# First attention: mask added by VectorE in a fused add-and-minimum instead of by a matmul

### What does this kernel compute?

```python
scores = jnp.einsum('bhqd,bhkd->bhqk', Q, K) / jnp.sqrt(jnp.float32(D_K))   # 16 heads, 256 x 256 each
scores = jnp.where(mask == 0, -jnp.inf, scores)                              # one mask for all batches and heads
attn = jax.nn.softmax(scores, axis=-1)
x = jnp.einsum('bhqk,bhkd->bhqd', attn, V)
```

### What was edited?

The mask is kept in float32. The identity matmul that put it into PSUM is gone, and each score matmul now starts its own PSUM group. VectorE runs, for each tile of 128 x 256, one `tensor_tensor_reduce` that adds the mask to the scores, writes the sum to a new SBUF buffer `masked` (two units deep) and gives the minimum of the row; ScalarE's exponential reads `masked` in place of PSUM. VectorE's copy of the transposes (128 x 512) is made in two of 128 x 256, and the minima of a unit are taken at two places: those of its first head after the second half copy two units earlier, those of its second head after the first half copy one unit earlier. In the setup one copy (the bf16 identity) falls away.

```diff
-        mask_b = sb("mask_b", [P, QT, S], BF16)
-        ident_b = sb("ident_b", [P, P], BF16)
+        mask_f = sb("mask_f", [P, QT, S])
+        masked = sb("masked", [P, 2, 2, QT, S])
...
-                        last = act.activation(pr[:, par, QT * i + t, :], ps_s[:, par, i, t, :], ACT.Exp,
+                        last = act.activation(pr[:, par, QT * i + t, :], masked[:, par, i, t, :], ACT.Exp,
                                               bias=nmx[:, par, QT * i + t:QT * i + t + 1], scale=-1.0)
...
-            def minima(b, u, par):
+            def wait_scores(b, u, i):
 
                 n = b * U + u
                 if not isinstance(b, int) or n >= 2:
-                    dve.wait_ge(pr_ready, 2 * (n - 1))
-                for i in range(2):
-                    rows = slice(QT * i, QT * (i + 1))
-                    dve.wait_ge(s_ps, 2 * n + i + 1)
-                    dve.tensor_reduce(nmx[:, par, rows], ps_s[:, par, i, :, :], AX.X, ALU.min).then_inc(nmx_ready, 1)
+                    dve.wait_ge(pr_ready, 2 * (n - 2) + i + 1)
+                dve.wait_ge(s_ps, 2 * n + i + 1)
+
+            def minima(u, i):
+
+                par = u % 2
+                for t in range(QT):
+                    last = dve.tensor_tensor_reduce(out=masked[:, par, i, t, :], in0=ps_s[:, par, i, t, :], in1=mask_f[:, t, :],
+                                                    scale=1.0, scalar=3e38, op0=ALU.add, op1=ALU.min,
+                                                    accum_out=nmx[:, par, QT * i + t:QT * i + t + 1])
+                last.then_inc(nmx_ready, 1)
...
             def body(b, par, first, last, ahead):
                 for u in range(U):
+                    if not (last and u == U - 1):
+                        wait_scores(b, u + 1, 1)
                     dve.wait_ge(t_ps, 2 * (b * U + u) + 1)
-                    dve.tensor_copy(prT[:, u % 4, 0, :, :], ps_t[:, 0, :, :]).then_inc(prT_dve, 1)
+                    dve.tensor_copy(prT[:, u % 4, 0, 0, :], ps_t[:, 0, 0, :])
+                    if not (last and u == U - 1):
+                        minima(u + 1, 1)
+                    if not (last and u >= U - 2):
+                        wait_scores(b, u + 2, 0)
+                    dve.tensor_copy(prT[:, u % 4, 0, 1, :], ps_t[:, 0, 1, :]).then_inc(prT_dve, 1)
+                    if not (last and u >= U - 2):
+                        minima(u + 2, 0)
...
-                    if not (last and u >= U - 2):
-                        minima(b, u + 2, u % 2)
...
-                pe.matmul(ps_s[:, u % 2, i, :, :], ident_b[:, :], mask_b[:, :, :], start=True, stop=False)
                 for t in range(QT):
                     last = pe.matmul(ps_s[:, u % 2, i, t, :], q.stacked[:, par, 2 * u + i, P * t:P * (t + 1)],
-                                     k.stacked[:, par, 2 * u + i, :], start=False, stop=t == QT - 1)
+                                     k.stacked[:, par, 2 * u + i, :], start=True, stop=True)
                 last.then_inc(s_ps, 1)
```

More of the change, by code:

```diff
@@ L387, in _ @@
             k.split(pool, 0, 0)
-            pool.wait_ge(setup, 9)
+            pool.wait_ge(setup, 8)
             normalize(0)
@@ L438, in _ @@
             statistics(0)
-            dve.wait_ge(ident_in, 16)
-            dve.tensor_copy(ident_b[:, :], kit.ident[:, :]).then_inc(setup, 1)
             dve.wait_ge(sd_ready, 1)
@@ L444, in _ @@
             dve.tensor_scalar(minus_bq[:, :], bq[:, :], -SCALE, None, ALU.mult).then_inc(minus_bq_ready, 1)
-            dve.tensor_scalar(mask_b[:, :, :], mask_i[:, :, :], 0.0, MASKED, ALU.is_equal, ALU.mult).then_inc(setup, 1)
+            dve.tensor_scalar(mask_f[:, :, :], mask_i[:, :, :], 0.0, MASKED, ALU.is_equal, ALU.mult).then_inc(setup, 1)
+            dve.wait_ge(setup, 2)
+            dve.tensor_reduce(seen[:, 0, :], mask_f[:, :, :], AX.X, ALU.min).then_inc(setup, 1)
             dve.wait_ge(setup, 3)
-            dve.tensor_reduce(seen[:, 0, :], mask_b[:, :, :], AX.X, ALU.min).then_inc(setup, 1)
+            dve.tensor_scalar(seen[:, 1, :], seen[:, 0, :], 0.0, None, ALU.is_equal).then_inc(setup, 1)
             dve.wait_ge(setup, 4)
-            dve.tensor_scalar(seen[:, 1, :], seen[:, 0, :], 0.0, None, ALU.is_equal).then_inc(setup, 1)
+            dve.reciprocal(seen[:, 2, :], seen[:, 1, :]).then_inc(setup, 1)
             dve.wait_ge(setup, 5)
-            dve.reciprocal(seen[:, 2, :], seen[:, 1, :]).then_inc(setup, 1)
+            dve.tensor_scalar(seen[:, 0, :], seen[:, 2, :], 0.0, None, ALU.mult).then_inc(setup, 1)
             dve.wait_ge(setup, 6)
-            dve.tensor_scalar(seen[:, 0, :], seen[:, 2, :], 0.0, None, ALU.mult).then_inc(setup, 1)
-            dve.wait_ge(setup, 7)
             for t in range(QT):
@@ L498, in _ @@
             dve.reciprocal(rstd[:, 0, PARTS[1]], rstd[:, 1, PARTS[1]]).then_inc(upd_ready, 1)
-            minima(0, 0, 0)
-            minima(0, 1, 1)
+            for u, i in ((0, 0), (0, 1), (1, 0)):
+                wait_scores(0, u, i)
+                minima(u, i)
             def body(b, par, first, last, ahead):
                 for u in range(U):
+                    if not (last and u == U - 1):
+                        wait_scores(b, u + 1, 1)
                     dve.wait_ge(t_ps, 2 * (b * U + u) + 1)
-                    dve.tensor_copy(prT[:, u % 4, 0, :, :], ps_t[:, 0, :, :]).then_inc(prT_dve, 1)
+                    dve.tensor_copy(prT[:, u % 4, 0, 0, :], ps_t[:, 0, 0, :])
[6 more added lines that the diff above has]
+                        minima(u + 2, 0)
                     if u == 3 and not last:
@@ L645, in _ @@
             step_k(1, 1, (q.taken, 2))
-            pe.wait_ge(setup, 3)
             for u in range(2):
```

### What does the profiler show before the change?

The page is one execution under the profiler, slowest core; times in us unless marked ns, Lnnn a source line. Parts: engine busy times, 40 slices in busy tenths (PEclk is TensorE's granted clock), DMA queues, the critical chain, the costliest instruction groups (busy, mean ns, idle before and its releaser), DMA issues. The chain is left out here.

```text
span 1921.8 us, 36389 instructions
## 1 busy us (share of the span) xinstructions
PE 1608.5 (84%) x12478; PEld 1279.1 (67%) x12478; DVE 1282.7 (67%) x2335; ACT 885.9 (46%) x1863; POOL 1188.7 (62%) x913
## 2 busy tenths in 40 slices
PE   3899999999688677888787887767469999999996
PEld 2566777776466445555554555446469999999996
DVE  3578777778678437786777778764866565555553
ACT  1666666666433244443353344212015555555554
POOL 3767666764155237776676677660037777777774
PEclk8899999999889868788898789775679999999998
DMA  6565565564100143223222322106537777777774
GB/s 198 160 187 151 156 186 158 155 179 148 45 6 0 61 104 99 62 78 87 76 76 73 85 66 77 39 12 266 205 95 208 210 216 216 217 213 212 215 207 125
DMA packets 113465, 255.81 MB, mean 133 GB/s; under 512 B 12480, under 2 KB 72384, under 8 KB 107136
## 3 DMA queue, kind: packets, MB, share of 16 engines
q1 hardware_dynamic: 72688, 151.57, 26.6%
q0 software_dynamic: 37440, 102.26, 19.5%
q10 hardware_dynamic: 3280, 1.25, 0.3%
HBM read 193.96 MB, written 61.08 MB: 133 GB/s over the span
## 5 line engine op out<-in xcount | busy, mean ns | idle before, releaser
L1086 POOL TENSOR_TENSOR c_tree<-c_pr 128x1024 f32<-128x1024 f32 x64 | 150.1, 2345 | 187.0 <-ACT c_pr L1030 186.9
L1890 PE MATMUL e_ps_y<-e_w_high,e_hT 128*128 128x256 f32 x1248 | 231.5, 285 | 12.6 <-DMA e_w_low<-weights_low,low_at 12.3
L1874 PE MATMUL e_ps_h<-e_rowsT,e_w_high 128*128 128x256 f32 x1248 | 238.7, 284 | 1.7 <-DMA e_w_low<-weights_low,low_at 1.7
L336 ACT ACTIVATE a_pr<-a_ps_s,a_nmx 128x256 f32<-128x256 f32 x512 | 202.4, 492 | 56.1 <-DVE a_nmx L475 56.0
L1030 ACT ACTIVATE c_pr<-c_ps_s 128x1024 f32<-128x1024 f32 x128 | 124.4, 1030 | 222.5 <-PE c_ps_s L1237 222.5
L1707 ACT ACTIVATE e_h<-e_ps_h,e_b_now 128x256 f32<-128x256 f32 x312 | 129.6, 466 | 169.0 <-PE e_ps_h L1874 153.4
L1130 DVE TENSOR_REDUCE c_mx<-c_ps_s 128x128 f32<-128x1024 f32 x128 | 150.3, 1215 | 78.6 <-PE c_ps_s L1226 76.0
L1874 PEld LDWEIGHTS e_ps_h<-e_rowsT,e_w_high 128*128 128x128 f32 x1248 | 201.1, 192 | 2.0 <-issue 2.0
L1890 PEld LDWEIGHTS e_ps_y<-e_w_high,e_hT 128*128 128x128 f32 x1248 | 191.1, 189 | 16.4 <-issue 15.9
L1765 POOL DMA_INDIRECT e_w_low<-weights_low,low_at x156 | 162.3, 1040 | 63.3 <-issue 35.3
L1811 DVE TENSOR_TENSOR e_hT<-e_h,e_hT 128x512 fp32r<-128x512 f32 x156 | 108.1, 693 | 111.9 <-ACT e_hT L1715 110.9
(11 more groups left out here) (230 smaller groups left out, 3879.6 us busy)
## 6 DMA issues: line engine op xcount, KB each, us to landing
a_w_whole<-in_w SPq DMA_DIRECT2D x16, 1024.0 KB, 7.4
weights_low<-a_w_low SPq DMA_DIRECT2D x16, 1024.0 KB, 5.5
w<-in_w SPq DMA_DIRECT2D x8, 2048.0 KB, 22.5
k_parts<-a_k_parts SPq DMA_DIRECT2D x16, 384.0 KB, 2.6
q_parts<-a_q_parts SPq DMA_DIRECT2D x16, 384.0 KB, 4.1
a_k_stacked<-k_parts SPq DMA_DIRECT2D x16, 384.0 KB
a_q_stacked<-q_parts SPq DMA_DIRECT2D x16, 384.0 KB, 4.7
k_parts<-c_k_parts SPq DMA_DIRECT2D x16, 384.0 KB, 2.6
```

What stands on the lines that cost most here:

```text
L336: last = act.activation(pr[:, par, QT * i + t, :], ps_s[:, par, i, t, :], ACT.Exp, bias=nmx[:, par, QT * i + t:QT * i + t + 1], scale=-1.0)
L1086: pool.tensor_tensor(tree[:, :, :], pr[:, i, 0:8, :], pr[:, i, 8:16, :], ALU.add).then_inc(tree_ready, 1)
L1874: last = pe.matmul(ps_h[:, f, :], w1_pair((w_high, w_low)[a], p)[:, c, P * (f % 2):P * (f % 2 + 1)], rowsT[b][:, c, :], start=c == 0 and ( ...
L1890: last = pe.matmul(ps_y[:, t, :], hT[a][:, p % 2, i, P * t:P * (t + 1)], w2_pair((w_high, w_low)[b], p)[:, i, :], start=p == 0 and t == 0 ...
```

### What were the times without the change?

| What | Value |
|---|---|
| Time, median of 3 runs (range) | 1924.88 us (1923.01 to 1927.0) |
| The profiled execution: its time / its span | 1923.6 us / 1921.8 us |
| TensorE matmul busy, whole span | 1608.5 us (84%) |
| VectorE busy, whole span | 1282.7 us (67%) |
| ScalarE busy, whole span | 885.9 us (46%) |
| GpSimd busy, whole span | 1188.7 us (62%) |
| First attention, about 58 to 504 us | 128 units |

### What was predicted before the run?

VectorE was to bound the first attention: 2.73 us less 1.30, plus 1.6 and 0.12, makes 3.13; writing minima out gives 3.45 to 3.6. At 3.57 us per unit, 11 us more: 1936 us, between 1898 and 1985.

### Faster or slower?

Change in run time: +6.4%.

The changed kernel takes 2047.62 us (2047.12 to 2050.9, 4 runs) against 1925.16 us; the ratio is 1.064, with a 95% interval from 1.0622 to 1.0659. That is 122 us more. All of it lies in the first attention: from the first to the last minimum it takes 570.2 us (57.6 to 627.8 us) in place of 444.9 us, so 4.45 us per unit in place of 3.48 us, while the span grew by 127.3 us.

The account below looks back on a forecast made before the run.

Parts of the forecast that it names:

- TensorE could go down to 3.06 us per unit: First attention: removing two mask matmuls takes 0.42 us per unit off TensorE's 3.48 us, leaving about 3.06 us.
- VectorE becomes the engine that sets the pace: First attention: VectorE goes from 2.73 to 3.45 to 3.6 us per unit, with a little idle time; 3.57 us taken.
- ScalarE "stays off the path": First attention: ScalarE only changes its source and does not set the pace; no time was added for it.
- The forecast of slower: Whole kernel: 1936 us forecast, 11 us more from the first attention; chance 0.54 for slower by over 0.2%.
- Writing the minimum out costs 0.08 to 0.12 us per tile: VectorE, first attention: an extra step ends each tile; four steps per unit bring 3.13 us to 3.45 to 3.6 us.
- the cut of the copy at 0.12 us: VectorE, first attention: cutting the copy of the transposes in two adds about 0.12 us per unit.
- The rival that the prediction named: First attention: free minimum, VectorE 3.15 us, unit about 3.28 us, 25 us less, 1900 us; faster by over 0.2%: chance 0.34.

### Why was the prediction wrong?

The main cause is the new order of VectorE's instruction stream. With the fused add-and-minimum kept and VectorE's order put back as it was, the kernel took 1931.6 us in place of 2047.6 us, so 116 of the 122 us lost go with the order (and with the cut of the copy that belongs to it). With the old mask matmuls and plain reductions kept and the new order alone put in, it took 2013.6 us against 1927.5 us (one run), 86 us more. The 34 us from there to the changed kernel come when the changed instructions are added to the new order; in the old order they cost 4 us (1931.6 against 1927.5 us).

- **TensorE could go down to 3.06 us per unit, and the unit takes what the fullest engine needs.** This is the step that failed: the pace was read from busy times alone, and so the new order of the same work was put at nothing. It was right that TensorE was full before (116 to 118 of 120 us), but a full engine is not the only limit: with the mask matmuls left out and nothing put in their place, the kernel took 1919.6 us against 1927.4 us (ratio 0.9968, 0.9946 to 0.9989), 8 us less and not 54. In the profiled execution of that kernel TensorE waits six times a batch, 3.5 us in all, where the kernel before had hardly a wait. Three of the waits (1.9 us) are for VectorE's once-per-batch steps: these hand-offs had been only just hidden. The other three (1.6 us) begin at the copy of the transposes behind VectorE's normalization of the new rows, and three instructions of that normalization take 4.4 us a batch in place of 2.2 us, in a stretch in which VectorE has no idle time. So the 46 us that did not come went in part to hand-offs and in part to these slower instructions; how much to each was not isolated. The prediction added busy times and never asked how long one unit takes from hand to hand.
- **VectorE becomes the engine that sets the pace, at 3.45 to 3.6 us, and ScalarE "stays off the path".** Neither held. VectorE is busy for 2.76 us per unit, and the unit takes 4.45 us; ScalarE stood idle for 250.9 us waiting for the minima, where it had been 56 us, and held TensorE by it. The forecast of slower had the direction of the result by a reason that wasn't the real one, and the time, 2048 us, lies far outside 1898 to 1985 us.
- **Writing the minimum out costs 0.08 to 0.12 us per tile.** Mis-sized. Two fused instructions in a row start 0.34 us apart, with the 83 ns instruction that reads the accumulator hidden beside the next one. Their group is busy for 194.3 us in 128 units, so four take 1.52 us where the two reductions took 1.30 us, and not 1.9 to 2.1 us. The Trainium skill, in "VectorE: DVE Perf Modes", section "Two Vector instructions with no wait between them", says that an instruction which also writes out its accumulator is two instructions; the trace agrees, each fused row has a row for the accumulator read, of 80 to 88 ns. That it is a second instruction did not mean a second duration.
- **What the prediction left out: the place of the work in the stream.** It priced the cut of the copy at 0.12 us and took the reordering as neutral. Two things moved. First, the once-per-batch steps, which free the PSUM bank that TensorE's next step needs, now stand behind two half copies and four fused minima, 2.0 us behind the first of them, where one copy of 0.69 us stood before. TensorE waits up to 2.2 us for them three times a batch, and up to 1.1 us a fourth time. With the steps moved right behind the first half copy the kernel took 1998.4 us, so this is 49 us. Second, the minima of the second head are taken a unit later. ScalarE works in order, idles up to 3.0 us for them (120 to 480 us), and its copies for TensorE queue behind its exponentials. With steps and both half copies at the front and only these minima late the kernel took 1997.7 us, 66 us above the fused kernel in the old order. That kernel also has the copy cut, which the fused kernel in the old order has not; the cut alone was not tried. The second half copy's lateness adds nothing: 1998.4 us with it late, 1997.7 us (one run) with it in front. These two parts were measured one after the other, so their split depends on that order.
- **What it left out besides: the clock.** In the new order the kernel with the mask matmuls kept a granted clock of 1.00 from 240 to 360 us, the one without them 0.94 and the changed one 0.91. Taking the matmuls away gained nothing there: 2023.1 us against 2013.6 us, one run each, which is too few to call it slower. How the further 25 us between the kernel without matmuls (2023.1 us) and the changed one (2047.6 us) divide between the fused instruction, ScalarE's new source and the clock was not tried.

The rival that the prediction named, 25 us less because the minimum is written out for nothing, had its condition fulfilled and still did not come. It asked that VectorE need no more than 3.15 us per unit. With the old order VectorE is busy for 310 of 360 us at 3.54 us per unit, so 3.05 us, and yet the fused kernel takes 1931.6 us, a ratio of 1.0021 (1.0006 to 1.0036). About 18.5 us of VectorE's time in that kernel is a one-column copy put in for the experiment, so the fused instruction may be worth a little more than this.

### What carries over to other kernels?

When a stage hands work around between engines that each run in order, write down for one unit when each hand-off is due, and check what a reordering puts in front of work that another engine waits for; the sum of busy times says nothing of it. An engine at 97% can be the limit and still give almost nothing when it is relieved (here 8 of 54 us), because a chain of hand-offs may lie just beneath and because the instructions of one engine may run longer where they overlap with those of another. Work whose result frees a buffer or feeds the next engine belongs ahead of work that is needed a unit later.

### What did the runs show of the hardware?

**The clock can fall behind a short wait of TensorE.** Part of the timeline of the changed kernel, its windows around it, and eight matmuls of the same shape at full clock further on (L555 at 341.56 us):

```profile
306.86 0.38 PE L615 MATMUL a_ps_s<-a_k_stacked,a_q_stacked 96*128 96x256 bf16 x2
...
309.43 0.65 PE L562 MATMUL a_ps_step<-identity,a_xn 128*128 128x128 f32 x4 [2.19 <-DVE a_upd L496]
...
310.77 3.47 PE L555 MATMUL a_ps_step<-a_xnT,a_wq 128*128 128x256 f32 x8
```

```profile
304.00:307.00 3.00, 3.00 (x22) 2.68 (x20) 0.95 (x3) 0.67 (x2) 1.48 (x1) 1.00 0.18 52
307.00:309.40 2.40, 0.25 (x3) 0.00 (x0) 2.26 (x11) 1.39 (x3) 0.00 (x0) 1.00 0.19 58
309.40:314.50 5.10, 5.07 (x22) 4.13 (x23) 4.27 (x17) 2.37 (x6) 0.00 (x0) 0.67 0.15 53
```

```profile
341.56 2.00 PE L555 MATMUL a_ps_step<-a_wo,a_onT 128*128 128x256 f32 x8
```

TensorE had full clock and stood idle for 2.19 us; in the stretch that follows the mean grant is 0.67, a mixture of 1.2 and 2.4 GHz, and eight matmuls of 128x256 take 3.47 us where they take 2.00 us at full clock. Over the whole stage the matmuls of this step (queries from `wq`) have a mean of 577 ns in the changed kernel and 389 ns in the kernel before. It does not happen behind each wait: in the same kernel TensorE waits 2.09 us ahead of 328.88 us, and from 328.8 to 334.0 us it is granted 1.00. Where it does happen, the wait costs more than its length.

**VectorE meets GpSimd, and how often depends on the phase.** The addition of two SBUF tensors at L57, in the kernel before, the changed one, and the one of before without the mask matmuls, the last with two more instructions of the normalization:

```profile
L57 DVE TENSOR_TENSOR a_xnew<-x_rows,a_upd 128x512 f32<-128x512 f32 x14 | 21.8, 1556 | 0.0
```

```profile
L57 DVE TENSOR_TENSOR a_xnew<-x_rows,a_upd 128x512 f32<-128x512 f32 x14 | 9.7, 692 | 2.7 <-DVE a_upd L496 1.7
```

```profile
L57 DVE TENSOR_TENSOR a_xnew<-x_rows,a_upd 128x512 f32<-128x512 f32 x15 | 27.8, 1850 | 0.0
...
L63 DVE TENSOR_SCALAR x_rows<-a_xnew 128x512 f32 x12 | 14.1, 1176 | 0.4
L68 DVE TENSOR_SCALAR mean_var<-a_aggr 128x4 f32 x12 | 13.1, 1090 | 1.7
```

The same instruction takes 1556, 692 and 1850 ns. The two below it take 598 and 408 ns in the kernel before and 427 and 170 ns in the changed one. In the changed kernel GpSimd stands idle while they run, in nearly every batch; in the other two it is at work. The Trainium skill, in "SBUF — State Buffer", section "Who interferes with whom", states that a VectorE instruction with two SBUF inputs contends with a GpSimd instruction that reads SBUF, and that one with at most one SBUF input, outside the modes that use both ports, does not. The rows agree: the fused instruction, with one input from PSUM and one from SBUF, takes 418 ns on average while GpSimd is busy for half of the time. The two others of the normalization have one SBUF input each; in which mode they ran no row shows. In the kernel without mask matmuls these instructions stand ahead of the copy that TensorE waits 0.55 us for, and over the stage the three take 57 us in place of 35 us, which sets 22 us against the 54 us of work that TensorE saved; what it cost the kernel was not isolated. In the fused kernel with the old order they take 52 us and in the changed one 18 us, so the loss by the new order came in spite of a gain here.
